# 384 keys' room a head instead of 361 for K's parts in SBUF and DRAM

**Profile.** How to read it: one execution, slowest core, us unless ns; L and a number is a source line. 1 busy time by engine, 2 the same in 40 slices (tenths; PEclk the granted TensorE clock), 3 DMA queues, 4 the chain that set the end, 5 groups by cost and what they waited for, 6 DMA issues and landing times.

```text
span 818.8 us, 24678 instructions
## 1 busy us (share of the span) xinstructions
PE 724.7 (89%) x8306; PEld 643.5 (79%) x8306; DVE 540.7 (66%) x1351; ACT 513.7 (63%) x1185; POOL 404.8 (49%) x451
## 2 busy tenths in 40 slices
PE   3688798989989998989988989877798999999997
PEld 3577687878878887878877878756798898989996
DVE  2376466667667667667766767664776958677675
ACT  3355476667667666767766767564565666665663
POOL 7345355446455544645645555214445555464643
PEclk8689699889999999999999999995999999999999
DMA  5889999797898989989979988910010101101000
GB/s 145 171 170 257 177 186 161 161 181 167 165 186 181 176 170 184 187 172 182 192 149 187 178 176 164 171 32 26 7 39 2 46 23 31 52 0 51 0 27 26
DMA packets 93617, 101.48 MB, mean 124 GB/s; under 512 B 35384, under 2 KB 86912, under 8 KB 90496
## 3 DMA queue, kind: packets, MB, share of 16 engines
q1 hardware_dynamic: 93572, 100.89, 59.8%
HBM read 71.39 MB, written 29.21 MB: 123 GB/s over the span
## 4 chain that ended last, share of the span: by engine, by line
PE 60%; DMA 17%; DVE 12%; SPq 3%; issue 3%; POOL 2%; ACT 1%; DVEq 0%; POOLq 0%; ACTq 0%
DMA qs<-mrow 13%; PE psum L972 10%; PE psum L985 9%; PE psum L914 8%; PE psum L1097 8%; PE psum L1083 7%; PE psum L961 4%; PE psum L1009 3%; PE psum L947 3%; PE psum L929 3%; DVE probs L873 2%; PE psum L995 2%; SPq L390 2%; DMA qs<-qscr 1%; PE psum L1070 1%
## 5 line engine op out<-in xcount | busy, mean ns | idle before, releaser
L717 DVE TENSOR_REDUCE negmax<-psum 100x1 f32<-100x361 f32 x512 | 253.2, 526 | 114.8 <-PE psum L914 111.5
L560 ACT ACTIVATE probs<-psum 128x400 f32<-128x400 f32 x384 | 177.3, 508 | 64.4 <-PE psum L972 62.1
L972 PE MATMUL psum<-qs,ks 98*128 98x100 bf16 x1536 | 138.2, 215 | 42.0 <-DMA qs<-mrow 39.5
L914 PE MATMUL psum<-ks,qs 96*100 96x361 bf16 x512 | 159.2, 332 | 11.3 <-DMA qs<-qscr 8.4
L972 PEld LDWEIGHTS psum<-qs,ks 98*128 98x128 bf16 x1536 | 105.6, 102 | 71.9 <-issue 35.7
L515 POOL TENSOR_TENSOR sq_lo<-sq,sq_hi 128x512 fp32r<-128x512 f32 (+2 forms) x84 | 99.0, 1179 | 109.2 <-ACT sq_hi L666 109.2
L873 DVE SCALAR_TENSOR_TENSOR probs<-psum,cw,probs 128x256 f32<-128x256 f32 x200 | 83.5, 477 | 54.4 <-PE psum L1097 53.7
L661 ACT ACTIVATE probs<-psum 128x512 f32<-128x512 f32 (+2 forms) x84 | 46.4, 552 | 71.7 <-PE psum L1083 71.6
L1097 PE MATMUL psum<-down_hi,sq_hi 128*128 128x256 f32 x300 | 85.5, 285 | 6.1 <-DVE probs L873 2.3
L985 PE MATMUL psum<-probs,vs 128*32 128x100 f32 (+1 forms) x3072 | 82.8, 255 | 5.3 <-ACT probs L560 5.0
L1097 PE MATMUL psum<-down_hi,sq_lo 128*128 128x256 f32 x300 | 85.0, 284 | 0.0
(11 more groups left out here) (129 smaller groups left out, 1720.8 us busy)
## 6 DMA issues: line engine op xcount, KB each, us to landing
kscr<-kp SPq DMA_DIRECT2D x32, 541.5 KB, 6.7
ks<-kscr SPq DMA_DIRECT2D x32, 541.5 KB, 7.2
ctx_raw<-in_ctx_t SPq DMA_DIRECT2D x32, 361.0 KB, 4.8
ks<-kscr SPq DMA_DIRECT2D x32, 361.0 KB, 8.2
qs<-qscr SPq DMA_DIRECT2D x192, 50.0 KB, 7.6
ks<-kscr SPq DMA_DIRECT2D x32, 180.5 KB, 9.1
qscr<-qp SPq DMA_DIRECT2D x32, 150.0 KB, 6.3
xl<-in_x SPq DMA_DIRECT2D x32, 100.0 KB
```

Source lines behind the costliest of these rows:

```text
L560: nc.scalar.activation(probs[0:KT, i], psum[0:KT, SCORE_BANK[i % 2], 0:HPU * SQ], ACT.Exp, scale=SCALE).then_inc(exp_ready, 1)
L717: nc.vector.tensor_reduce(negmax[:, h:h + 1], psum[0:SQ, ROW_BANK[h % 2], 0:SK], axis=AX_X, op=ALU.max, negate=True).then_inc(max_ready, 1)
L914: mm(psum[0:SQ, ROW_BANK[h % 2], 0:SK], qs[0:ROWS, b.buf, h], ks[b.buf][0:ROWS, h * SK:(h + 1) * SK], start=True, stop=True).then_inc(row_ ...
L972: ins = mm(psum[0:KT, SCORE_BANK[u % 2], j * SQ:(j + 1) * SQ], ks[b.buf][0:MROWS, h * SK + t * KT:h * SK + (t + 1) * KT], qs[0:MROWS, b.bu ...
```

**Old kernel.**

| what | value |
|---|---|
| median of 3 runs | 820.87 us (819.43 to 823.14) |
| the profiled execution's own time | 820.65 us |
| its span in the profile | 818.8 us |
| PE busy | 724.7 us (89%) |
| DVE, ACT, POOL busy | 540.7, 513.7, 404.8 us |
| DMA moved | 101.48 MB in 93,617 packets |
| chain that ended last | PE 60%, DMA 17% (qs<-mrow 13%), DVE 12% |

**Reference program.**

```python
x = x + tanh(g_xattn) * cross_attention(layernorm(x), ctx, ctx)   # below
x = x + tanh(g_ffn) * moe(layernorm(x))                          # 8 experts, top 2, and a shared one

def cross_attention(query, key, value):       # (32, 100, 256), (32, 361, 256)
    Q = (query @ Wq + bq).reshape(B, 100, 16, 16).transpose(0, 2, 1, 3)
    K = (key @ Wk + bk).reshape(B, 361, 16, 16).transpose(0, 2, 1, 3)
    V = (value @ Wv + bv).reshape(B, 361, 16, 16).transpose(0, 2, 1, 3)
    scores = einsum('bhqd,bhkd->bhqk', Q, K) / sqrt(16)
    attn = softmax(scores)
    return einsum('bhqk,bhkd->bhqd', attn, V).transpose(0, 2, 1, 3).reshape(B, 100, 256) @ Wo + bo
```

**Change tried.** Each head's keys have 384 places instead of 361 in kp, kscr and ks. The 23 extra places of kp are set to zero once at the start and go along to DRAM and back; the matmuls take each head's columns at h * 384. The zero fill behind the last head of ks falls away. Operations on kp write and read its first 361 keys, as before.

```diff
@@ -45,7 +45,7 @@
 MROWS = ROWS + 2
 KT = 128
 KLAST = SK - 2 * KT
-KPAD = 3 * KT - SK
+KP = 3 * KT
 NT = 3
 HPU = 4
 UNITS = H // HPU * NT
@@ -118,7 +118,7 @@
 
 
 def build(nc, x, ctx_t, g_x, g_f, wq, bq, wk, bk, wv, bv, wo, bo, gate_t, gate_b, up_t, down_t, sup_t, sdown_t, out):
-    kscr = nc.dram_tensor("kscr", [B, 3, E, SK], BF16, kind="Internal").ap()
+    kscr = nc.dram_tensor("kscr", [B, 3, E, KP], BF16, kind="Internal").ap()
     qscr = nc.dram_tensor("qscr", [B, 3, E, SQ], BF16, kind="Internal").ap()
     x2scr = nc.dram_tensor("x2scr", [TOK, E], F32, kind="Internal").ap()
 
@@ -191,11 +191,11 @@
             def sb1(name, shape, dt=F32):
                 return early.enter_context(nc.sbuf_tensor(name, shape, dt))
 
-            kp = sb1("kp", [128, 3, 3, 2, SK], BF16)
+            kp = sb1("kp", [128, 3, 3, 2, KP], BF16)
             ctx_raw = sb1("ctx_raw", [128, CI, SK])
             ctx_hi, ctx_lo = (sb1(n, [128, 3, CI, SKP], F32R) for n in ("ctx_hi", "ctx_lo"))
             kf, kr = sb1("kf", [128, 2, SK]), sb1("kr", [128, 2, SK])
-            ks_buf = {i: sb1(f"ks{i}", [128, H * SK + KPAD], BF16) for i in (2, 0, 1)}
+            ks_buf = {i: sb1(f"ks{i}", [128, H * KP], BF16) for i in (2, 0, 1)}
             ks = [ks_buf[i] for i in range(3)]
             vs = sb1("vs", [128, 3, NT, H, DV])
         up_hi, down_hi = sb("up_hi", [128, CI, NJ * HID], F32R), sb("down_hi", [128, NJ, E], F32R)
@@ -366,7 +366,7 @@
                     sp.wait_ge(kscr_out[bv.buf], (bv.round + 1) * 16)
                     kv = kscr[bv.n].rearrange("r (d h) k -> (r d) (h k)", h=H)
                     for lo, n in ((0, 3), (3, 2), (5, 1)):
-                        sp.dma_start(ks[bv.buf][lo * D:(lo + n) * D, 0:H * SK], kv[0:n * D]).then_inc(ks_in[bv.buf], 16)
+                        sp.dma_start(ks[bv.buf][lo * D:(lo + n) * D], kv[0:n * D]).then_inc(ks_in[bv.buf], 16)
                     sp.wait_ge(qscr_out[bv.buf], (bv.round + 1) * 16)
                     for r in range(6):
                         sp.dma_start(qs[r * D:(r + 1) * D, bv.buf].rearrange("p h q -> p (h q)"),
@@ -474,7 +474,7 @@
                 if bl is not None:
 
                     gp.wait_ge(k_ready, 2 * bl.n + 2)
-                    nc.gpsimd.tensor_tensor(kp[:, b, 1], kf[:], kp[:, b, 0], ALU.subtract).then_inc(k_chain, 1)
+                    nc.gpsimd.tensor_tensor(kp[:, b, 1, :, 0:SK], kf[:], kp[:, b, 0, :, 0:SK], ALU.subtract).then_inc(k_chain, 1)
                 if be is not None:
                     gp.wait_ge(xr_in[be.buf], (be.round + 1) * 16)
                     wait(gp, x2_ready, be.n - 2)
@@ -488,7 +488,7 @@
                 if bl is not None:
                     gp.wait_ge(kr_ready, bl.n + 1)
                     gp.wait_ge(k_chain, bl.n + 1)
-                    nc.gpsimd.tensor_tensor(kp[:, b, 2], kr[:], kp[:, b, 1], ALU.subtract).then_inc(kp_ready, 1)
+                    nc.gpsimd.tensor_tensor(kp[:, b, 2, :, 0:SK], kr[:], kp[:, b, 1, :, 0:SK], ALU.subtract).then_inc(kp_ready, 1)
 
                     gp.wait_ge(q_ready, bl.n + 1)
                     nc.gpsimd.tensor_tensor(qp[:, b, 1], qf[:], qp[:, b, 0], ALU.subtract)
@@ -585,7 +585,7 @@
                         wait(act, kscr_out[bl.buf], bl.round * 16)
                         for half in range(2):
                             act.wait_ge(k_mm, 2 * bl.n + half + 1)
-                            split_first(kf[:, half], kp[:, bl.buf, 0, half], psum[:, K_BANK[half], 0:SK],
+                            split_first(kf[:, half], kp[:, bl.buf, 0, half, 0:SK], psum[:, K_BANK[half], 0:SK],
                                         bk_s[:, half:half + 1], k_ready)
                     if bv is not None and i in V_AT:
                         evict_v(bv, V_AT.index(i))
@@ -689,8 +689,7 @@
             nc.vector.memset(half_neg[:], -0.5)
             for parts in (ctx_hi, ctx_lo):
                 nc.vector.memset(parts[:, :, :, SK:SKP].bitcast(F32), 0.0)
-            for i in range(3):
-                nc.vector.memset(ks[i][0:ROWS, H * SK:], 0.0)
+            nc.vector.memset(kp[:, :, :, :, SK:], 0.0)
             nc.vector.memset(eps_s[:], EPS).then_inc(fills, 1)
 
             def fill_v_and_bias():
@@ -738,7 +737,7 @@
                     if bl is not None and h == KR_AT:
                         dve.wait_ge(k_ready, 2 * bl.n + 2)
                         wait(dve, kp_ready, bl.n)
-                        nc.vector.tensor_tensor(kr[:], kf[:], kp[:, b, 0], ALU.subtract).then_inc(kr_ready, 1)
+                        nc.vector.tensor_tensor(kr[:], kf[:], kp[:, b, 0, :, 0:SK], ALU.subtract).then_inc(kr_ready, 1)
                     if bf is not None and h == OUT_AT + 1:
                         dve.wait_ge(o_mm, bf.n + 1)
                         dve.wait_ge(xb_ready, bf.n + 1)
@@ -911,7 +910,7 @@
                 if h == 0:
                     pe.wait_ge(qs_in[b.buf], (b.round + 1) * (6 * 16))
                     pe.wait_ge(ks_in[b.buf], (b.round + 1) * (3 * 16))
-                mm(psum[0:SQ, ROW_BANK[h % 2], 0:SK], qs[0:ROWS, b.buf, h], ks[b.buf][0:ROWS, h * SK:(h + 1) * SK],
+                mm(psum[0:SQ, ROW_BANK[h % 2], 0:SK], qs[0:ROWS, b.buf, h], ks[b.buf][0:ROWS, h * KP:h * KP + SK],
                    start=True, stop=True).then_inc(row_mm, 1)
 
             def k_proj(b, half):
@@ -969,7 +968,7 @@
                 c, t = unit(u)
                 for j in range(HPU):
                     h = c * HPU + j
-                    ins = mm(psum[0:KT, SCORE_BANK[u % 2], j * SQ:(j + 1) * SQ], ks[b.buf][0:MROWS, h * SK + t * KT:h * SK + (t + 1) * KT],
+                    ins = mm(psum[0:KT, SCORE_BANK[u % 2], j * SQ:(j + 1) * SQ], ks[b.buf][0:MROWS, h * KP + t * KT:h * KP + (t + 1) * KT],
                              qs[0:MROWS, b.buf, h], start=True, stop=True)
                 ins.then_inc(score_mm, 1)
```

**After the run.** Faster: a run takes 2.7% less time than it did.

The changed kernel took 797.14 us, the median of 4 runs (793.93 to 798.48), against 821.34 us of the kernel before beside it (4 runs, 819.43 to 823.14). The ratio is 0.973, 95% interval 0.968 to 0.979: faster by 24 us. The profiled execution took 797.95 us and has a span of 796.2 us.

What follows compares the result with a forecast made beforehand. It took the busy DMA queue, felt through TensorE's wait for the row maxima, as the bound in attention. Write 0.8 us a step shorter, added bytes 0.5 us, net 0.3 us over some 28 steps: 8 us less, 812 us, range 797 to 833.

Steps and rivals of the forecast that it cites:

- What bounds the kernel: Attention steps: DMA queue nearly always busy, share 0.89; its changes reach the end through the scores' wait for row maxima, 39.5 us.
- The price of the added bytes: DMA queue in attention: kscr write grows 34.5 KB, ks reads 69 KB a sequence, about 0.5 us of queue a step.
- The gain of the boundary: kscr write in attention: 768 runs a sequence no longer start on any even byte; write shorter by 0.8 us a step.
- net 0.3 us a step less in front of the maxima: TensorE's wait for row maxima: the part of the write's gain kept, 8 us over some 28 steps.
- 58 ns a run before and 40 ns after: kscr write, each DMA engine: a 722-byte run takes 58 ns, a 768-byte one would take 40.
- since congestion stays: Queue before the row maxima: reason for not keeping all of the 0.8 us a step; net 0.3 us.
- The other side: kscr runs cost by bytes alone; 0.5 us a step passes whole to the wait, adding 14 us: 835 us; slower's chance 0.27.

Runs made afterwards that it cites:

- run 128: The changed kernel with the DRAM scratch kscr started 128 bytes later, so runs and rows lie on 128-byte boundaries, not 256-byte ones: 797.6 us, ratio 0.997.

**Why the time came out lower than predicted.**

The main cause of the gain is the boundary on which the writes of K's parts to DRAM start. With the DRAM scratch alone moved by 2 bytes, so that both its write and its read back start off the boundary, the padded kernel took 825.3 us; with only the read back moved by 2 bytes, on the same chip, 785.9 us. The 39.5 us between them are the write's start. Most of it reaches the end through one wait: the row maxima travel in two small transfers issued behind this write, and TensorE's wait for them was 25.4 us shorter in the second kernel, its busy time 11.4 us. In the first comparison, where the time fell by 24 us, the same wait fell from 39.5 to 15.6 us.

- What bounds the kernel was right: the queue is busy at 0.89 of its engines' time in attention, and what the change does to it shows in the wait for the row maxima. That transfer's part of the chain of waits went from 108 to 72 us.
- The price of the added bytes, 0.5 us a step or 14 us over 28 steps, was right in size as far as the runs can tell. With 369 keys' room, so 8 places more and no boundary, the kernel took 4.6 us more than the one before, which makes about 13 us for 23 places (6 to 22 us by the interval).
- The gain of the boundary was mis-sized for the first comparison, and this is the step that failed: 0.8 us a step for the boundary, of which after the bytes a "net 0.3 us a step less in front of the maxima" was left, 8 us in all. Measured were 24 us, which over the same 28 steps is 0.86 us a step net, and with the bytes' 0.5 us added back an estimated 1.4 us a step for the boundary. The 0.8 us came from a price of 58 ns a run before and 40 ns after, both from averages over mixed traffic in two stages, and the discount "since congestion stays" had no row behind it.
- On two chips later the same terms came out nearly as predicted. The pair of kernels stood there at 0.988 (0.981 to 0.995) and 0.987 (0.984 to 0.990), so 9 to 11 us, or 0.3 to 0.4 us a step net. And the kernel with 369 places took 15.2 us more than the padded one; with the bytes of the 15 places between them, 9 us by the price above, that makes 24 us, or 0.85 us a step for the boundary. As the prediction was worked out from the trace of the slower comparison, and its discount was a guess, this agreement is at least in part luck.
- What differs is the kernel before: 821 us in the first comparison, 795 to 796 us on these two chips. Its wait for the row maxima was 39.5 us in the first trace and 21.8 us in one taken later, and its write of K's parts landed at 6.7 and 6.2 us. Why writes off the boundary cost more in the first comparison stays open.
- The other side, that runs cost by bytes alone and the time goes to 835 us, did not come about. But a padded kernel without the boundary does go that way: 825.3 us, 3.0% over the kernel before on its chip.
- One thing was not in the sum: in the first comparison TensorE's mean granted clock rose from 0.944 to 0.961, and its busy time fell by 8.0 us for the same matmuls. The gain does not hang on it: in later traces of the two kernels, each from another chip, the clock was 0.966 and 0.964 and the busy time 711.5 and 711.1 us, and the span was still 8.6 us shorter with a wait for the row maxima of 8.5 in place of 21.8 us. Whether the clock rose because the waits got shorter was not tried.
- How far a shorter landing carries can't be read from its median: the row maxima landed 0.7 us earlier at the median in the first comparison (3.3 for 4.0 us) and also in those later traces (3.0 for 3.7), with gains of 24 and about 10 us.

**What to carry to other kernels.**

Where short runs are written to DRAM by a queue that is nearly always busy, count their starts as well as their bytes: 6% of padding that puts every run of 700 to 800 bytes on a 32-byte boundary or coarser paid for itself here, and the same padding two bytes off did not. Look for the cheapest padding that gives the boundary: 368 places did here what 384 did. And to size such a change, find the small transfer on the critical chain that stands behind the bulk one, and read how long it flies at its least and at its median. For the row maxima before the change:

```profile
DMA to landing us min/median/max: 1.6/4.0/6.5
```

The difference, 2.4 us a step here, is an estimate of the most that a quicker queue in front of it can give back. The padding brought the median to 3.3 us. And measure such a gain on more than one chip: it was 2.7% in one comparison and 1.2 to 1.3% in two others.

**What the runs showed of the hardware.**

- A write to DRAM in runs of 768 bytes costs by where its runs start: off by 2 bytes the 576 KB landed in 7.1 us, on the boundary in 5.3 us on the same chip. For a read in rows of 12 KB no such price shows: rows started off by 2 bytes landed in 7.1 and 7.2 us, rows on the boundary in 7.5 us on the same chip.
- A small transfer issued behind the write lands later with it. The write landed in 5.3, 5.9, 6.4 and 7.1 us in four of the kernels, and the row maxima of 3.1 KB in 2.8, 3.2 to 3.3, 3.9 and 4.0 us.
- The source of the write in SBUF may start 2 bytes off: it landed in 5.5 us.
- Boundaries of 32 bytes nearly suffice: runs of 736 bytes at multiples of 32 landed in 5.4 us, runs of 738 bytes at even addresses in 6.4 us (on another chip), with nearly the same number of bytes. The Trainium skill's page "Collectives: The Full Stack", section "Rules for kernel authors", asks for 32-byte aligned buffers so that no read-modify-write arises; it says so of collectives, and these landings agree with it for a plain write, though no trace here shows what the engine does inside.
- A finer boundary is not all: with every run 128 bytes behind a 256-byte boundary the write landed in 5.9 us and the kernel took 797.6 us, against 5.5 us and 791.0 us with only the SBUF source moved, and 5.3 us and 785.9 us with only the read moved, on the same chip.
- The same program took 821 us in the first comparison and 795 to 800 us later on three chips, with the same instructions and packets (mean granted clock 0.944 in the first trace and 0.966 in a later one). The padded kernel differed less: 797 us at first and 786 us on two of the later chips.
